# A graph network on one core: where edges are counted and placed by source tile, and how offsets are loaded

### What is the reference?

```python
# layer 0: one weight matrix for each of 16 edge types
xw = jnp.einsum('rof,nf->rno', W, feat)
out0 = segment_sum(xw[etype, src], dst)
# layer 1: the mean of source plus destination over the edges of a node
out1 = x + segment_sum(x[src] + x[dst], dst) / clip(counts, 1)
# layer 2: two graph convolutions
h = relu(segment_sum((x @ W1)[src] * norm[:, None], dst) + b1)
out2 = relu(segment_sum((h @ W2)[src] * norm[:, None], dst) + b2)
# layer 3: an edge network whose messages are summed by SOURCE
h = silu(concat([x[src], x[dst], attr, weight / 5]) @ ew1 + eb1)
m = silu(h @ ew2 + eb2)
agg = segment_sum(m, src)
out3 = x + silu(concat([x, agg]) @ nw1 + nb1) @ nw2 + nb2
```

### What was edited?

Counting moves into the first pass: two bins with each of its chunks 2 to 27 (52 bins, the last three empty), each count one comparison over 1568 columns and one reduction to 56 numbers, and no scan. The sums over lanes move to the degree stage, and the bases to product 1, ahead of its tiles. Placing runs through all three products, 17, 16 and 16 bins, one behind every third tile, and the product's loops are unrolled by 12 tiles and not by 4. In the edge stage the register loads of offsets on VectorE and TensorE keep their stated range, but emit no tests of it. Some buffers are laid out anew.

```diff
+NBINS = 2 * (NCH - 2)
...
-        bin_f = sb("bin_f", [P, NT])
+        bin_f = sb("bin_f", [P, NBINS])
...
-        TS = [sb(f"TS{b}", [P, 512], bf16) for b in range(2)]
-        OT = [sb(f"OT{b}", [P, 512], bf16) for b in range(2)]
+        bits = sb("bits", [P, 4 * 512], bf16)
+        TS, OT = ([bits[:, (2 * a + b) * 512:(2 * a + b + 1) * 512] for b in range(2)] for a in range(2))
+        src_tile = bits[:, 0:KT]
...
-        cum = tail[:, KT // 2:KT // 2 + NT * NCE // 2].bitcast(mybir.dt.float16).rearrange("p (b n) -> p b n", n=NCE)
-        AT = KT // 2 + NT * NCE // 2
+        AT = KT // 2 + NBINS * NCE // 2
+        in_bin = tail[:, KT // 2:AT].bitcast(mybir.dt.float16).rearrange("p (b n) -> p b n", n=NCE)
         part_end, bin_base = (tail[:, AT + n * NPART * NT:AT + (n + 1) * NPART * NT].rearrange("p (h b) -> p h b", b=NT)
                               for n in range(2))
-        tile_at = tail[:, AT + 2 * NPART * NT:AT + 2 * NPART * NT + 3 * NPART]
+        tile_at = tail[:, AT:AT + 3 * NPART]
...
                     ch.link(nc.vector.tensor_scalar(part_i, src_i, 7, None, ALU.logical_shift_right))
+                    nc.vector.tensor_copy(src_tile, part_i)
...
                     def chunk(i, u, c, first):
                         if l == 0:
                             dve_counts(dve, i, u, c, first)
+                            if not first:
+                                for n in range(2):
+                                    count_bin(dve, i * 4 + (2 * u + n - 4))
                         dve.wait_ge(gathered[u], (i + (past + 1)) * (16 * CH))
                         if not first:
...
-        def bin_tiles(dve):
-
-            ch.link(nc.vector.tensor_scalar(run.bitcast(i32), src_i, 7, None, ALU.logical_shift_right))
-            ch.link(nc.vector.tensor_copy(dst_tile, run.bitcast(i32)))
-
-        def find_bin(b, n):
-
-            nc.vector.tensor_scalar(hits, dst_tile, bin_f[:, ds(b, 1)], None, ALU.is_equal).then_inc(bins_made, 1)
-            nc.vector.wait_ge(bins_made, n)
+        def match_bin(dve, b, n):
+
+            nc.vector.tensor_scalar(hits, src_tile, bin_f[:, ds(b, 1)], None, ALU.is_equal).then_inc(bins_made, 1)
+            dve.wait_ge(bins_made, n)
+
+        def count_bin(dve, b):
+
+            match_bin(dve, b, b * 2 + 1)
+            with nc.allow_low_precision(reason="whole numbers up to CE"):
+                nc.vector.tensor_reduce(in_bin[:, ds(b, 1), :].rearrange("p o n -> p (o n)"),
+                                        hits.rearrange("p (n k) -> p n k", k=CE), AX.X, ALU.add).then_inc(bins_made, 1)
+            dve.wait_ge(bins_made, b * 2 + 2)
+
+        def place_bin(dve, b):
+
+            done = b * 4 + 2 * NBINS
+            match_bin(dve, b, done + 1)
             nc.vector.tensor_tensor_scan(run, hits, hits, 0.0, ALU.add, ALU.max).then_inc(bins_made, 1)
-            nc.vector.wait_ge(bins_made, n + 1)
-
-        def count_bin(b):
-
-            find_bin(b, b * 2 + 1)
-            nc.vector.tensor_copy(cum[:, ds(b, 1), :].rearrange("p o n -> p (o n)"),
-                                  run.rearrange("p (n k) -> p n k", k=CE)[:, :, CE - 1])
-
-        def place_bin(b):
-
-            find_bin(b, b * 4 + (2 * NT + 1))
+            dve.wait_ge(bins_made, done + 2)
             for h in range(NPART):
                 ins = nc.vector.scalar_tensor_tensor(out=run[:, part_cols(h)], in0=run[:, part_cols(h)],
                                                      scalar=bin_base[:, h, ds(b, 1)], in1=hits[:, part_cols(h)],
                                                      op0=ALU.add, op1=ALU.mult)
             ins.then_inc(bins_made, 1)
-            nc.vector.wait_ge(bins_made, b * 4 + (2 * NT + 3))
+            dve.wait_ge(bins_made, done + 3)
             nc.vector.tensor_tensor(slot_f, slot_f, run, ALU.add).then_inc(bins_made, 1)
-            nc.vector.wait_ge(bins_made, b * 4 + (2 * NT + 4))
+            dve.wait_ge(bins_made, done + 4)
+
+        def dve_part_counts(dve):
+
+            here = run_parts[0].rearrange("p (h b) -> p h b", b=NT)
+            for h in range(NPART):
+                ins = nc.vector.tensor_reduce(here[:, h, :], in_bin[:, 0:NT, (UPTO[h - 1] if h else 0):UPTO[h]], AX.X, ALU.add)
+            ins.then_inc(bin_counts, 1)
...
+        def dve_take_sums(dve):
+            dve.wait_ge(bin_sums, 1)
+            nc.vector.tensor_copy(run_parts[1], PS[4][:, 0:NB])
+            nc.vector.tensor_copy(run_parts[2], PS[5][:, 0:NB])
...
-            def in_fours(eng, body):
-                for s in range(4):
+            def in_twelves(eng, body):
+                for s in range(12):
                     body(0, s, s, True)
-                with eng.Fori(1, NT // 4) as i:
-                    for s in range(4):
-                        body(i, s, i * 4 + s, False)
-                body(NT // 4, 0, NT - 1, False)
+                with eng.Fori(1, NT // 12) as i:
+                    for s in range(12):
+                        body(i, s, i * 12 + s, False)
+                body(NT // 12, 0, NT - 1, False)
...
-                    if l == 2:
-                        pe_bin_sums(pe)
+                        in_twelves(pe, tile)
                     unless(pe, body)
...
-                        if l == 1:
-                            count_bin(t)
-                        elif s % 2 == 0 and (first or not isinstance(i, int)):
-                            place_bin(i * 2 + (s // 2 + 24 * (l - 2)))
-                        elif l == 3 and isinstance(i, int) and i:
-                            place_bin(NT - 1)
+                        if s % 3 == 2:
+                            place_bin(dve, i * 4 + (s // 3 + FIRST_BIN))
...
-                        in_fours(dve, tile)
+                        if l == 1:
+                            dve_bin_bases(dve)
+                        in_twelves(dve, tile)
+                        if l == 1:
+                            place_bin(dve, PLACE[0] - 1)
 
                     def alone():
-                        with dve.Fori(*((0, NT), (0, 24), (24, NT))[turn]) as b:
-                            (count_bin if l == 1 else place_bin)(b)
-                    if l == 1:
-                        bin_tiles(dve)
-                    elif l == 2:
-                        dve_bin_bases(dve)
+                        if l == 1:
+                            dve_bin_bases(dve)
+                        with dve.Fori(FIRST_BIN, FIRST_BIN + PLACE[turn]) as b:
+                            place_bin(dve, b)
                     unless(dve, body, alone)
...
                     nc.tensor.matmul(PS[2][:, 0:1], ones[:, :], mean[:, 0:1], start=True, stop=True).then_inc(overs, 1)
+                    pe_bin_sums(pe)
...
                     nc.vector.tensor_scalar(tot[:, :], PS[7][:, 0:NT], 0.5, None, ALU.mult).then_inc(cum_sb, 1)
+                    dve_part_counts(dve)
                     dve.wait_ge(doubled, 1)
...
                     nc.vector.tensor_scalar(cross[:, :], cross[:, :], last_dst[:, 0:1], goes_out[:, 0:1],
                                             ALU.is_equal, ALU.mult)
+                    dve_take_sums(dve)
...
+            IN_RANGE = "tile_row holds P times a block number, clamped to NT - 1 blocks where it is made"
...
                     def bins(m, k, n):
                         return nc.values_load_multi_w_load_instructions(
                             tile_row[:, ds((m * BLOCK + k) * GR, n * GR)], engines=[nc.vector.engine], min_val=0,
-                            max_val=NP - P)[1]
+                            max_val=NP - P, skip_runtime_bounds_check_because=IN_RANGE)[1]
...
                     def sources(m, k, early):
                         at = nc.values_load_multi_w_load_instructions(
                             tile_row[:, ds((m * BLOCK + k) * GR, GR)], engines=[nc.tensor.engine], min_val=0,
-                            max_val=NP - P)[1]
+                            max_val=NP - P, skip_runtime_bounds_check_because=IN_RANGE)[1]
```

More of the change, by code:

```diff
@@ L63 @@
 assert NCH % 2 == 0 and NCE % 2 == 0 and NH % 2 == 1
-assert UPTO[-1] == NCE and all(g * GR * P >= n * CE * P + NT * (P - 1) - P + 1 for n, g in zip(PART_TURNS, PART_GROUPS))
+assert NBINS >= NT and UPTO[-1] == NCE and all(g * GR * P >= n * CE * P + NT * (P - 1) - P + 1 for n, g in zip(PART_TURNS, PART_GROUPS))
 assert NGROUPS * GR <= TA and P * TA <= 1 << POS_BITS and TA * W % (NCH * 512) == 0
@@ L264, in _ @@
                                    allow_small_or_imprecise_dtypes=True)
-                    nc.gpsimd.iota(bin_f[:, :], pattern=[[1, NT]], base=0, channel_multiplier=0,
+                    nc.gpsimd.iota(bin_f[:, :], pattern=[[1, NBINS]], base=0, channel_multiplier=0,
                                    allow_small_or_imprecise_dtypes=True)
@@ L927, in gnn_kernel @@
         tile_in = [sem(f"tile_in{s}") for s in range(4)]
-        bins_made, counted_bins, bin_sums = (sem(n) for n in ("bins_made", "counted_bins", "bin_sums"))
```

(98 more changed lines are left out.)

### What does the profiler show before the change?

How to read it: one execution, slowest core, us unless ns; L and a number is a source line. 1 busy time by engine, 2 the same in 40 slices (tenths; PEclk the granted TensorE clock), 3 DMA queues, 4 the chain that set the end, 5 groups by cost and what they waited for, 6 DMA issues and landing times. The chain is left out here.

```text
span 6477.8 us, 136818 instructions
## 1 busy us (share of the span) xinstructions
PE 4094.8 (63%) x33555; PEld 3064.8 (47%) x33556; DVE 4056.2 (63%) x13596; ACT 2308.6 (36%) x4845; POOL 3345.8 (52%) x3285
## 2 busy tenths in 40 slices
PE   6624333333333333848686219888888888888997
PEld 2411111111111113848685117777777777777886
DVE  1657777777777775989796335555555555555444
ACT  2143444444333330000001115455555455455554
POOL 0577777777777762000000577666666666667100
PEclk6556667666666665979797559999999999999998
DMA  6187666666666652848482345555555555555322
GB/s 227 68 304 249 222 218 222 224 218 218 228 231 232 232 185 104 331 155 316 172 314 79 123 148 191 171 185 183 182 186 185 171 179 184 182 182 173 98 87 70
DMA packets 547623, 1234.76 MB, mean 191 GB/s; under 512 B 203028, under 2 KB 243853, under 8 KB 510078
## 3 DMA queue, kind: packets, MB, share of 16 engines
q1 hardware_dynamic: 258268, 621.42, 28.4%
q10 hardware_dynamic: 160290, 406.74, 16.7%
q0 software_dynamic: 128608, 202.58, 9.6%
HBM read 617.24 MB, written 626.78 MB: 192 GB/s over the span
## 5 line engine op out<-in xcount | busy, mean ns | idle before, releaser
L1524 POOL DMA_INDIRECT slots<-wide_buf,key_flat x1568 | 1594.8, 1017 | 761.3 <-issue 543.5
L583 POOL DMA_INDIRECT wide_buf<-rel_table,get_rows x1568 | 1628.6, 1039 | 551.2 <-issue 530.0
L836 PE MATMUL PS<-xt 128*128 128x392 bf16 x2496 | 735.5, 417 | 1231.1 <-DVE xt L812 1203.5
L836 PEld LDWEIGHTS PS<-xt 128*128 128x128 bf16 x2496 | 204.3, 110 | 1666.7 <-DVE xt L812 1543.3
L1560 DVE SCALAR_TENSOR_TENSOR wide_buf<-wide_buf,same 128x128 f32<-128x128 f32 x1567 | 551.2, 352 | 594.6 <-issue 589.5
L812 DVE TENSOR_SCALAR xt<-lane,key_rel 128x392 bf16<-128x392 f16 x2496 | 830.8, 333 | 0.0
L1055 PE MATMUL PS<-xt,wide_buf 128*128 128x192 bf16 x7203 | 634.4, 252 | 263.5 <-DVE xt L1090 159.6
L1708 PE MATMUL PS<-xt 128*128 128x128 f32 x4024 | 606.5, 297 | 231.8 <-DVE cross L1594 228.4
L1055 PEld LDWEIGHTS PS<-xt,wide_buf 128*128 128x128 bf16 x7203 | 621.1, 143 | 277.8 <-DVE xt L1090 161.1
L1594 DVE TENSOR_TENSOR cross<-cross,PS 128x128 f32 x2012 | 568.5, 283 | 199.2 <-PE PS L1708 137.0
L607 DVE TENSOR_TENSOR_SCAN wide_buf<-PS,wide_buf 128x56 f32<-128x56 f32 x1792 | 402.7, 309 | 435.9 <-DMA wide_buf<-rel_table,get_rows 435.9
(11 more groups left out here) (268 smaller groups left out, 5446.4 us busy)
## 6 DMA issues: line engine op xcount, KB each, us to landing
wide_buf<-counts SPq DMA_DIRECT2D x147, 1568.0 KB, 8.5
slots<-zeros ACTq DMA_DIRECT2D x28, 6656.0 KB
xt<-slots SPq DMA_DIRECT2D x503, 364.0 KB
q_starts<-zeros ACTq DMA_DIRECT2D x28, 3584.0 KB
wide_buf<-q_starts SPq DMA_DIRECT2D x56, 1792.0 KB
counts<-node ACTq DMA_DIRECT2D x52, 1568.0 KB, 5.8
sums<-wide_buf SPq DMA_DIRECT2D x28, 1792.0 KB, 10.1
rel_table<-wide_buf ACTq DMA_DIRECT2D x49, 512.0 KB, 2.6
```

The costliest lines, as they stand in the source:

```text
L583: nc.gpsimd.indirect_dma_start(G[u][:, k, :], None, table, rows(get_rows[:, u, k:k + 1]))\
L836: ins = nc.tensor.matmul(PS[b][:, 0:WC], place_hot[b][:, j, :], key_hot[b][:, j, :], start=j == 0, stop=j == WJ - 1)
L1524: nc.gpsimd.indirect_dma_start(slots, rows(put_at[:, u, k:k + 1]), RB[u][:, k, :], None)\
```

### How fast was the old version?

| | us |
|---|---|
| median of three runs | 6484.02 |
| profiled execution, its time / its span | 6479.54 / 6477.8 |
| product 1, stretch 2550 to 2825: TensorE busy, VectorE busy | 207.31, 252.34 |
| product 2, stretch 2883 to 3135: the same | 212.30, 229.72 |
| product 3, stretch 3206 to 3460: the same | 214.82, 229.37 |
| between products 1 and 2, stretch 2825 to 2883: the same | 2.98, 46.83 |
| edge stage with scatters, 3620 to 6130: TensorE, VectorE, GpSimd busy | 1998.40, 1299.53, 1628.20 |
| its end without them, 6130 to 6400: the same | 267.70, 112.63, 0.00 |
| L957 in all (8 parts of 49 bins) / L962, mean of one | 135.1 / 1.792 |
| L950, mean of one (end values of a count) | 0.211 |
| L1071 and L1075, mean of one (the sum of a product tile) | 0.358 and 0.284 |

### What happened to the run time?

The edit saved 4.6% of the run time.

The kernel after takes 6182.47 us (median of four runs, 6174.26 to 6185.83), the kernel before on the same chip 6479.84 us; the ratio is 0.9537, 95% interval 0.9526 to 0.9548. That is 297 us less. The profiled execution took 6185.83 us, its span is 6184.1 us, 293.7 us under the span before.

The account below looks back on a forecast made before the run. VectorE's work was taken to hold back the products and edge stage, GpSimd to pace the first pass, TensorE the last 270 us. Terms: -105 - 15 + 4 + 5 - 160 = -271 us, so 6213 us, between 6110 and 6345.

Parts of the forecast that it names:

- The products: Three product loops: at TensorE's better rate, with VectorE needing less time than TensorE, about 105 us come off.
- the bases: Gap between two products: the bases leave it and hide behind the first tiles, about 15 us more off.
- The floor of 212 us for a product: Product loops: 2401 matmuls at 681 in 60 us need 212 us, against about 245, 250 and 252 us.
- The first pass and the degree stage: Counts fit VectorE's waits for gathers, costing 0 to 15 us, likeliest 5; sums in the degree stage add 4 us.
- The edge stage: Edge stage: without tests VectorE gains 5 us a turn, scatters allow 3 to 4; about 160 us off over 52 turns.
- half of the 2.6 us pause: Edge stage: half of VectorE's 2.6 us pause for each pair of groups was supposed to be range tests.
- TensorE's tests: End of the edge stage: the last 270 us are TensorE's (busy 267.7) and stay.

### Why was the prediction right, and which of its steps were not?

The prediction was 6213 us (6110 to 6345) and faster; the time is 6182 us, 297 us under the kernel before where 271 were forecast. The sum was near in part by luck: the products and their gaps gave 61 us more than forecast, the edge stage 41 us less.

**The main cause.** VectorE's stream was shortened in two places where it set the pace, and TensorE's a little in the second: about 181 us come from the products and the gaps around them, and about 119 us from the edge stage; 6 us are given back ahead of the products (293.7 us between the two profiled executions). In the products VectorE had a scan of 3.43 us behind every tile or every second one; in product 1 a tile took it 5.2 us (from one sum's start at 2806.74 us to the next at 2811.93), and TensorE needs 4.1 us for the 49 matmuls of one.

```profile
2806.74 0.36 DVE L1071 TENSOR_REDUCE node<-PS 128x192 f32 x1
...
2808.12 3.43 DVE L944 TENSOR_TENSOR_SCAN xt<-wide_buf 128x1568 f32<-128x1568 bf16 x1
...
2811.93 0.36 DVE L1071 TENSOR_REDUCE node<-PS 128x192 f32 x1
```

With half of the scans gone and the rest spread over three products, TensorE ran without a pause: 730 matmuls in 60 us instead of 541, each product 199 to 201 us instead of 241 to 249. With the scans of the new placements done twice, everything else as in the kernel after, the same part took 129 us more; with the loops of the old kernel unrolled by 12 and no work moved, that part lost 12.6 us of the 181 and the whole kernel took 6486.4 us, no less than before. In the edge stage the main cause is VectorE's range tests of loaded offsets: with them put back alone, 98 of the 119 us were gone again, and 20 us with TensorE's tests put back alone.

**The products (forecast 105 us, and 15 us for the bases; measured 181 us).** The mechanism was right and the size was off. The floor of 212 us for a product was scaled from 681 matmuls in 60 us, but in that stretch TensorE had been busy only 56.74 of 60 us, so it still held idle time; 681 matmuls in 56.74 us would have given 200 us, and where TensorE is never idle a product took 199.4 us. That term was 13 us too high in each product: 137.6 us came off the three, where about 105 were taken. (The lengths it named, 245, 250 and 252 us, less 212 us are 111 us and not 105; the measured ones were 240.7, 247.4 and 249.4 us.) The Trainium skill, TensorE: Matmul & The Clock Gate, section "Wait — 56ns, not 53.3ns?", puts back-to-back matmuls at the columns over 2.4 GHz plus about 2.5 ns; an estimate from it is 82.5 ns for 192 columns and 198 us for 2401 matmuls. The trace agrees: 60 us / 730 = 82.2 ns at a granted clock of 1.00. The gaps gave 43.5 us, where 15 were forecast: 20.9 us between products 1 and 2, 4.9 us between 2 and 3, and 17.7 us behind product 3. The prediction overlooked VectorE's backlog. Before, it still had a placement to scan when it had summed the last tile, and began that scan at 3471.77 us, 15 us after TensorE's last product matmul began; now its last product instruction begins at 3306.15 us, 6.6 us after.

**The first pass and the degree stage (forecast 9 us lost; measured 6.3 us).** Right. The counts used 126 us of VectorE (52 reductions of 1.79 us, forecast 1.84, and 52 comparisons of 0.63 us), its wait for the gathers fell by 138 us, and the last gather started 5.4 us later. The room is not entirely free: 130 us more of comparisons made the gathers' own time grow by 15 us, from 1632.0 to 1647.0 us, with the same idle time between them; with the first pass unchanged the gathers took up to 1636.5 us, so at least 10 us of it are the comparisons'. The Trainium skill, SBUF — State Buffer, section "SBUF: two separate sides", says that some VectorE instructions lock GpSimd out of a port pair both use, and that GpSimd then cannot write DMA descriptors. The growth of the gathers agrees in kind, at 8 to 12 per cent of the added time; no run here tells this lock from another cause.

**The edge stage (forecast 160 us; measured 119 us).** That the tests sat in VectorE's stream and set a turn was right: with the tests put back on VectorE alone the kernel took 6280.1 us, 98 us more. Their share was guessed at half of the 2.6 us pause; it was three quarters, as the pause fell to 0.64 us, and the profile of before had it: 2012 register operations of 183 ns and 2012 assertions of 23 ns, 414 us in all. The step that failed is what this would be worth: 3 to 4 us a turn of GpSimd's 4.1 us of waiting for VectorE, 160 us in all, while a turn went only from 42.4 to 40.0 us. Most of what VectorE won it spent on waits for others. From the first to the last scatter its pauses of the kind that held the tests fell by 449 us, 8 us a turn, while its wait for TensorE rose from 107.6 to 310.5 us, that for scatters to land from 105.9 to 188.2 us and that for ScalarE from 108.0 to 176.8 us. In two of four turns GpSimd still starts 0.8 us after VectorE's last row, now after pauses of 3.1 and 4.3 us, where these were 9.5 and 11.1 us. That is 3.3 us a turn, as forecast. What the forecast left out is a third pause of GpSimd in four turns, in which VectorE's last row is long done: it grew from 2.2 to 7.0 us, which gives back 1.2 us a turn. VectorE now stands still in it too (5.6 us); the profile names no releaser, and the cause was not found. TensorE does not set the turn alone either: without 8 of its 39 matmuls in each group, 0.44 us, the scatters took 29.8 us less, where those of some 415 groups were worth 415 x 0.44 = 183 us.

**TensorE's tests (forecast: the end of the edge stage stays).** Wrong by a little. With the tests put back on TensorE alone the kernel took 6202.5 us, 20 us more, and the stretch behind the last scatter 460.8 us instead of 449.9. It was 458.9 to 460.8 us in all three kernels with these tests and 448.8 to 449.9 us in all five without. TensorE's sequencer hides most of its 164 ns an offset behind queued matmuls, not all.

**What stays open.** The edge stage's time depends on something outside its code. The scatters took 2244.9 and 2250.2 us in two kernels whose edge stage was that of the kernel after (2214.1 us): the one with the scans of the placements done twice, and the one with the comparisons of the counts done five times. They took 2342.8 us in the old kernel with its product loops unrolled by 12, against 2324.0 us. In the first two, GpSimd's idle time before its scatters was 696.5 and 694.7 us, against 666.6 us: in one turn of four it waited 8.1 us and not 4.3 us for VectorE's last row. The granted clock from the first to the last scatter was 0.89 in both, against 0.91. The code ahead differed, and so did where the instructions lie and the moment the stage began; these two kernels also ran on another chip than the three experiments on tests and loops. None of this was told apart. So terms of under 40 us of the edge stage are not settled by one kernel each, and the 29.8 us of the lighter groups is such a term. The 98 us of VectorE's tests is above it, and so is the change of the products, which is read from their own stretch.

### What carries over to other kernels?

When two engines share a loop, take the floor of the faster from a stretch in which it is busy throughout, or divide its count by its busy time; a "good" stretch can still hold idle time. Look at the sequencer's own instructions on the line of a register load: an idle time called issue can be register arithmetic and range tests; here TensorE hid most of them behind its matmuls, and VectorE did not. Work moved into an engine's longer wait for another was nearly free here: 126 us in a wait of 436 us moved the end of the first pass by 5 us. But the gain of a relieved engine ends at the next engine's wait, and in a round of four engines that was at 98 us of the 414 taken off VectorE. And do not take a small row of waits between two engines for their absence: look whether the one still starts right behind the other.

### What did the runs show of the hardware that was not expected?

- A range test of a loaded offset took 183 + 23 ns of VectorE's sequencer and 146 + 18 ns of TensorE's, more than the share of the load itself (0.6 us for eight offsets on VectorE, 75 ns each).
- Cutting 8 of 39 matmuls of a group (0.44 us) behind the last scatter, where TensorE had been busy throughout, shortened the group from 4.22 to 4.20 us only, since they had covered ScalarE's activation of the same group.
- 130 us of added bf16 comparisons on VectorE lengthened GpSimd's indirect gathers by 10 to 15 us without adding to the idle time between them.
- A stage of 2214 us whose code was unchanged took up to 36 us more in two kernels with other code ahead of it, at a granted clock of 0.89 and not 0.91; another chip is a rival cause that was not excluded.
